# Hyperbolic attention loop: the r products on GpSimd, the gate matmuls in the small bank, one head of four with two roots

## What was changed

The products r go from VectorE (`head_u`) to GpSimd (new `head_r`), which first gathers the reciprocals of k of the group into a small tile `RBG`. The gate matmuls write columns 128 to 511 of the bank `SMALL` in place of `WIDE`, and stand ahead of the scores of head 1. Only head 0 takes two roots; head 1 takes the v pass and one root. On VectorE `head_u` of head 0 moves behind the attention layer norm; on GpSimd `keep_y1` moves behind the adds and the r products.

```diff
-TWO_ROOTS = (0, 1)
+TWO_ROOTS = (0,)
...
+        RBG = sb("recip_k_group", [P, QT, GH])
...
+        GATE = SMALL[:, D:D + HID0]
...
             def ffn_gate(k):
-                pe.wait_ge(S["up_ev"], k + 1)
+                need(pe, "silu_done", k)
                 for c in range(3):
-                    ins = nc.tensor.matmul(WIDE[:, c * P:(c + 1) * P], WG[:, c * P:(c + 1) * P], Y1T[:],
+                    ins = nc.tensor.matmul(GATE[:, c * P:(c + 1) * P], WG[:, c * P:(c + 1) * P], Y1T[:],
...
                     ffn_up(i - 6)
+                    ffn_gate(i - 6)
                 if has(1):
                     scores(i + 1, 1)
-                if has(-6):
-                    ffn_gate(i - 6)
...
+            def head_r(n, j):
+
+                if j == 0:
+                    need(pool, "rb_ready", tiles_by(n + 4), alone=True)
+                    nc.gpsimd.tensor_copy(RBG[:], RB[:, ds((n // QT) % 3 * QT, QT), ds((n % QT) * GH, GH)]).then_inc(S["rbg_ready"], 1)
+                    need(pool, "rbg_ready", n + 1, alone=True)
+                need(pool, "recip_q_ev", 4 * n + j + 1, alone=True)
+                need(pool, f"added_{j}", 16 * n, alone=True)
+                for kt in range(QT):
+                    ins = nc.gpsimd.tensor_scalar(U[:, j, kt * SEQ:(kt + 1) * SEQ], RAS[:, j, :],
+                                                  RBG[:, kt, j:j + 1], 1.0 / EPS, ALU.mult, ALU.min)
+                ins.then_inc(S["r_done"], 1)
...
                         if j > 0:
                             add(i, j)
-                        if j == 1 and has(-6):
-                            keep_y1(i - 6)
-                elif has(-6):
+                if has(1):
+                    for j in range(GH):
+                        head_r(i + 1, j)
+                if has(-6):
                     keep_y1(i - 6)
...
             def head_u(n, j):
-
-                b, g = n // QT, n % QT
-                dve.wait_ge(S["recip_q_ev"], 4 * n + j + 1)
-                if j == 0:
-                    need(dve, "rb_ready", tiles_by(n + 4))
-
-                roots_added(dve, n - 1, j)
-                for kt in range(QT):
-                    ins = nc.vector.tensor_scalar(U[:, j, kt * SEQ:(kt + 1) * SEQ], RAS[:, j, :],
-                                                  RB[:, (b % 3) * QT + kt, ds(g * 4 + j, 1)], 1.0 / EPS, ALU.mult, ALU.min)
-                ins.then_inc(S["r_done"], 1)
...
-                if has(1):
-                    head_u(i + 1, 0)
                 if has(-6):
                     layernorm_attention(i - 6)
                 if has(-6):
                     copy_y1_turned(i - 6)
+                if has(1):
+                    head_u(i + 1, 0)
...
                 if has(1):
                     head_u(i + 1, 3)
+                    head_v(i + 1, 1)
```

More of the change, by code:

```diff
@@ L228, in emit @@
             x_loaded xt_ps xt_ev qkvb_ps qkvb_ev xres_ready ysq_ready m_ready n0_ready newton sn_ready th_ready
-            ball_chain yhat_ready yhsq_ready scal_ready vp_ready rb_ready split_chain qk_ready
+            ball_chain yhat_ready yhsq_ready scal_ready vp_ready rb_ready rbg_ready split_chain qk_ready
             qk_turned_ps recip_q_ps qk_turned_ev recip_q_ev score_ps r_done u_done v_done roots_done added_0 added_1 added_2 added_3 ln_done e_done pv_done first_root vg_ready ot_ev o_ps o_ev
@@ L362, in project_tile @@
                 need(pe, "qkvb_ev", k)
-                need(pe, "silu_done", gated)
+                need(pe, "up_ev", gated)
                 nc.tensor.transpose(PXT, XIN[:], IDF[:]).then_inc(S["xt_ps"], 1)
@@ L447, in ffn_up @@
                 pe.wait_ge(S["y1t_ev"], k + 1)
-                need(pe, "silu_done", k)
+                need(pe, "up_ev", k)
                 need(pe, "qkvb_ev", tiles_by(k + 14))
@@ L788, in silu @@
                 need(act, "down_ps", k)
-                nc.scalar.activation(SG[:], WIDE[:, 0:HID0], ACT.Tanh, scale=0.5).then_inc(S["gate_tanh"], 1)
+                nc.scalar.activation(SG[:], GATE, ACT.Tanh, scale=0.5).then_inc(S["gate_tanh"], 1)
             def spread_rows(k):
@@ L1094, in prologue @@
                     split_scalars(k - 2)
+                for j in range(GH):
+                    head_r(0, j)
             def body(pool, i, has):
@@ L1293, in keep_recip_q @@
                 dve.wait_ge(S["recip_q_ps"], 4 * n + j + 1)
+                need(dve, "r_done", 4 * n - 4 + j + 1)
                 nc.vector.tensor_copy(RAS[:, j, :], BCPV[:]).then_inc(S["recip_q_ev"], 1)
             def head_u(n, j):
-                b, g = n // QT, n % QT
-                dve.wait_ge(S["recip_q_ev"], 4 * n + j + 1)
-                if j == 0:
-                    need(dve, "rb_ready", tiles_by(n + 4))
-                roots_added(dve, n - 1, j)
-                for kt in range(QT):
-                    ins = nc.vector.tensor_scalar(U[:, j, kt * SEQ:(kt + 1) * SEQ], RAS[:, j, :],
-                                                  RB[:, (b % 3) * QT + kt, ds(g * 4 + j, 1)], 1.0 / EPS, ALU.mult, ALU.min)
-                ins.then_inc(S["r_done"], 1)
                 with dve.If(general > 0):
@@ L1386, in finish_silu @@
                 dve.wait_ge(S["gate_tanh"], k + 1)
-                nc.vector.scalar_tensor_tensor(SG[:], SG[:], 1.0, WIDE[:, 0:HID0], ALU.add,
+                nc.vector.scalar_tensor_tensor(SG[:], SG[:], 1.0, GATE, ALU.add,
                                                ALU.mult).then_inc(S["silu_done"], 1)
```

## The program it belongs to

```python
q, k, v = (hyperbolic_project(split_heads(x @ W.T + b)) for W, b in ...)
q = q * sigmoid(radial)
dist2 = q_norm2 + k_norm2_t - 2.0 * qk
denom = maximum((1.0 - q_norm2) * (1.0 - k_norm2_t), EPS)
dist = arccosh(maximum(1.0 + 2.0 * dist2 / denom, 1.0 + EPS)) / (sqrt_c + EPS)
attn = softmax(-dist / sqrt(HEAD_DIM))
x = layernorm(x + (attn @ v) @ Wo.T + bo + x @ Wb.T + bb)
x = layernorm(x + (silu(x @ wg.T) * (x @ wu.T)) @ wd.T)
```

## Baseline

| what | before |
|---|---|
| median of 3 runs | 1867.48 us |
| profiled execution, its own time | 1866.26 us |
| span of its trace | 1864.5 us |
| VectorE busy, share of the span | 1403.3 us, 75% |
| ScalarE busy | 1274.0 us, 68% |
| TensorE busy (matmuls) | 1231.6 us, 66% |
| GpSimd busy | 593.7 us, 32% |
| from 400 to 800 us: VectorE, ScalarE, GpSimd busy | 350.96, 361.71, 137.26 us |
| one ScalarE root over 128x2048, mean | 1.91 us |

### Profiler output for the unedited kernel

How to read it: one execution, slowest core, us unless ns; L and a number is a source line. 1 busy time by engine, 2 the same in 40 slices (tenths; PEclk the granted TensorE clock), 3 DMA queues, 4 the chain that set the end, 5 groups by cost and what they waited for, 6 DMA issues and landing times. The chain is left out here.

```text
span 1864.5 us, 20673 instructions
## 1 busy us (share of the span) xinstructions
PE 1231.6 (66%) x4268; PEld 525.7 (28%) x4268; DVE 1403.3 (75%) x2731; ACT 1274.0 (68%) x1175; POOL 593.7 (32%) x977
## 2 busy tenths in 40 slices
PE   2345665776667676776677665655513988969888
PEld 0111111322222222322232222222312444444534
DVE  5787877888888888888889867773476777868721
ACT  3379999989998999899998989888211323323221
POOL 4323323333333333343334211111155453525400
PEclk9998666667666766676667666776665998989989
DMA  1046646654556456644665455645100000000000
GB/s 34 6 92 137 137 93 133 124 110 93 111 120 131 96 103 122 131 100 98 122 131 105 91 119 118 124 91 106 60 0 1 1 0 12 1 11 0 0 12 12
DMA packets 32149, 143.78 MB, mean 77 GB/s; under 512 B 3808, under 2 KB 14304, under 8 KB 15712
## 3 DMA queue, kind: packets, MB, share of 16 engines
q0 software_dynamic: 18432, 134.23, 35.7%
q1 hardware_dynamic: 13664, 8.94, 1.6%
HBM read 6.84 MB, written 2.10 MB: 5 GB/s over the span
## 5 line engine op out<-in xcount | busy, mean ns | idle before, releaser
L1320 DVE SCALAR_TENSOR_TENSOR u<-scores,u 128x1024 f32<-128x1024 f32 x256 | 301.6, 1220 | 16.7 <-PE scores L403 4.0
L1305 DVE TENSOR_SCALAR u<-recip_q_bc,recip_k 128x512 f32<-128x512 f32 x512 | 241.2, 534 | 66.7 <-DMA v<-u 47.7
L768 ACT ACTIVATE w<-v 128x2048 f32<-128x2048 f32 x128 | 243.5, 1912 | 67.8 <-PE bc_pv L415 67.7
L415 PE MATMUL bc_pv<-w,v_group 128*9 128x512 f32 x1024 | 265.1, 674 | 13.9 <-ACT w L774 13.9
L774 ACT ACTIVATE w<-w,curvature_sb 128x2048 f32<-128x2048 f32 x128 | 245.9, 1992 | 0.4
L636 PE MATMUL scores<-u,qk_rows 128*128 128x512 f32 x512 | 222.7, 597 | 0.0
L403 PE MATMUL scores<-op_q,op_k 64*128 64x512 bf16 x512 | 191.7, 508 | 26.1 <-DVE u L1320 25.5
L1037 POOL DMA_DIRECT2D v<-u x128 | 114.6, 949 | 153.5 <-ACT u L742 113.2
L1329 DVE SCALAR_TENSOR_TENSOR v<-u 128x2048 f32<-128x2048 f32 x64 | 146.3, 2287 | 0.0
L636 PEld LDWEIGHTS scores<-u,qk_rows 128*128 128x128 f32 x512 | 98.6, 193 | 125.3 <-issue 124.4
L742 ACT ACTIVATE u<-u 128x2048 f32<-128x2048 f32 x64 | 122.4, 1912 | 2.0
(11 more groups left out here) (268 smaller groups left out, 2331.5 us busy)
## 6 DMA issues: line engine op xcount, KB each, us to landing
v<-u POOLq DMA_DIRECT2D x128, 1024.0 KB, 7.2
x_in<-in_x SPq DMA_DIRECT2D x32, 64.0 KB, 1.8
qk_rows<-in_h SPq DMA_DIRECT2D x2, 1024.0 KB
out_x<-x_res SPq DMA_DIRECT2D x8, 256.0 KB, 2.2
qk_rows<-in_w SPq DMA_DIRECT2D x3, 256.0 KB
w_qkvb_sb<-in_w_qkvb SPq DMA_DIRECT2D x1, 256.0 KB, 2.6
qk_rows<-in_pos_emb SPq DMA_DIRECT2D x16, 0.3 KB
w<-in_w_gate SPq DMA_DIRECT2D x1, 192.0 KB, 3.2
```

Of the source, the lines that this page charges most:

```text
L415: ins = nc.tensor.matmul(BCPV[32 * j:32 * j + HD + 1, :], VG[:, kt, j, :], W[:, j, kt * SEQ:(kt + 1) * SEQ], start=(kt == 0), stop=(kt == ...
L768: nc.scalar.activation(W[:, j, :], V[:, j, :], ACT.Ln, bias=0.0 if j in TWO_ROOTS else 1.0, scale=1.0 if j in TWO_ROOTS else 2.0).then_inc ...
L1305: ins = nc.vector.tensor_scalar(U[:, j, kt * SEQ:(kt + 1) * SEQ], RAS[:, j, :], RB[:, (b % 3) * QT + kt, ds(g * 4 + j, 1)], 1.0 / EPS, ALU ...
L1320: nc.vector.scalar_tensor_tensor(u, SC[half][:].rearrange("p a b -> p (a b)"), 0.0, u, ALU.max, ALU.mult).then_inc(S["u_done"], 1)
```

## Expected

No engine is full; ScalarE, the busiest, waits for the product with V, which VectorE feeds. Terms 0.4 + 0.1 + about 0.3 make some 0.8 us a step, 25 us over 31 steps: 1892 us, range 1835 to 1935.

## On the chip

The edit cost 30.5% of the run time.

The kernel with the change takes 2437.78 us (median of 4 runs, 2436.39 to 2439.15) against 1867.7 us in the same session: ratio 1.3053, 95% interval 1.303 to 1.3075. That is slower by 570 us, far outside the forecast range.

A forecast was written before the change was run, and what follows sets the result against it.

The forecast's parts named there:

- some 0.8 us a step: Attention loop: 0.4 + 0.1 + about 0.3 us of handovers, 25 us over 31 steps; slower had chance 0.59.
- The duration of r: GpSimd's r products: one estimated at 0.7 us, a little over a same-size copy's 0.61; four are 2.8 us.
- What an r costs: Attention loop: each 0.1 us that r differs moves the step by 0.4 us, or 12 us in all.
- That r stands behind the adds and holds up u of head 0: GpSimd's order: next group's head 0 comes behind all four add issues; its r is there at 821.5, then u follows.
- The rest of the sum: Apart from r's duration: add issues to 817.9, small copy and waits 0.8, u, norms and copy, handovers about 0.3 us.
- its terms of 2.36 and 2.2 us: After r of head 0: u takes 2.36 us, ball norms and copy of the last reciprocal row 2.2 us.
- 826.3: Time when the last reciprocal row's copy frees the bank for the product with V, against 825.87 before.
- The gain of ScalarE's root: ScalarE loses one root of 1.91 us a step; coming through in every step it would give 59 us.
- strongest way to faster: r as quick as the copy, adds issued without backlog: ScalarE's 1.91 us saved every step, about 1808 us; faster 0.30.

## Looking back

### Why the prediction was wrong

**The main cause.** GpSimd needs 1.99 us for each of the r products, 16 of them in a step, and makes them one after the other ahead of work that VectorE waits for. With r put back on VectorE alone, and all other parts of the change kept, the kernel takes 1886 us in place of 2438: 552 of the 570 us. The forecast gave slower the largest chance, 0.59, but for some 0.8 us a step; in the middle of the loop the step grew by 19 us, from 37.55 to 56.55.

**The duration of r: the step that failed first.** The forecast took 0.7 us for one r, "a little over" the 0.61 us of a GpSimd copy of the same size. Measured are 1.99 us, 2.07 from one to the next. A copy and a multiplication with a minimum are not the same instruction on this engine: a copy in the same place took 0.62, one arithmetic step with a factor for each partition 1.55, two steps with constants 1.92, the full r 1.99. The trace of before held a warning, which the forecast passed over for the copy: GpSimd's tensor-scalar operation in the second layer took 1.35 us for only 256 strided elements.

```profile
L1166 POOL TENSOR_SCALAR v_hat<-v 128x256 f32<-128x256 f32 x4 | 5.4, 1352 | 0.6 <-POOL w L1162 0.4
```

The Trainium skill, page "GPSIMD Engine Reference", section "Elementwise — side-by-side cycle accounting", says that a body of up to two operations runs at 1.03 cycles an element, which at the 1.2 GHz of the same page would make an estimated 0.44 us for 512; the 1.99 us here don't agree. The same page of the Trainium skill, section "Engine selection", gives elementwise work to VectorE, and calls GpSimd roughly line-rate with one input. With 1.99 against 0.55 us the traces agree with the first and not with the second.

**What an r costs: the step that failed second.** The forecast said that each 0.1 us of r moves the step by 0.4 us, since only the four r of head 0 stand in the path to the product with V. By that rule an r of 1.99 us gives 1892 + 12.9 x 12 = 2047 us, not 2438. Between r of one arithmetic step and the full r, 0.44 us apart, the step grew from 48.1 to 56.55 us: 1.9 us for each 0.1. All sixteen stand in the path: from one r to the next it is 1.54 and 2.07 us, and sixteen times that difference is the growth of the step. The product with V no longer closes the loop. It closes through GpSimd's own order: VectorE's y_hat releases a square on GpSimd, behind it stand the adds, behind them all r of the next group, then GpSimd's casts and copies and the squares of the next projection, for which VectorE waits 3.0 us before it can make the next y_hat. In the trace that circle is 23.5 us plus 33.05 us of r, 56.55 us, the measured step; with r of one arithmetic step it is again 23.5 us plus 24.6 us of r, the 48.1 us measured. GpSimd is nearly full in it, at work on its list for 52.1 of the 56.55 us. A kernel with the casts and the squares ahead of r was not run.

**That r stands behind the adds and holds up u of head 0: right.** VectorE waits 10.7 us there in each step. With only head 0 left on GpSimd the wait is 11.4 us and the kernel takes 2167 us: u of head 0 starts 14.0 us after y_hat, against 4.9 with r on VectorE, and the rest of VectorE's order moves with it. With all heads on GpSimd the circle above is longer and covers this wait. With only heads 2 and 3 on GpSimd, twice as many products, the kernel takes 2169 us. There the step is again that longer circle, with eight r and a wait of 9.2 us for an accumulating DMA; that the two times are so near is chance. So with part of the products on GpSimd, which is then busy for 174 and 264 of 400 us, the loss goes neither with the number of products nor with how full GpSimd is, but with where a circle passes through them.

**The rest of the sum: too low.** With r replaced by a copy of 0.62 us the forecast's own rule gives 1892 - 0.8 x 12 = 1882 us, 15 us above the kernel before; measured are 1916, which is 49 us above. A slip of addition made the forecast higher, not lower: from r at 821.5 its terms of 2.36 and 2.2 us lead to 826.06 and not to the 826.3 that it went on with, 0.24 us a step. Where the missing 34 us come from is open. VectorE waited 5.2 us a step for r of head 0 in that run, a wait of the kind that was forecast. GpSimd's waits for adds that have not landed (194.7 us), which the forecast left out, stand ahead of the other heads, whose r VectorE hardly waited for.

**The gain of ScalarE's root: not seen.** The forecast's strongest way to faster counted on 1.9 us a step, if r is as quick as the copy and the adds come without backlog. With r as a copy the first condition was met and the second was not, and the kernel was 2.6% slower than before. With r on VectorE the root is gone too, and the kernel is 1% slower than before (1.0088 to 1.0122); but there the added v pass comes on top of VectorE's r. Which of the remaining parts costs these 19 us was not tried.

**The range** of 1835 to 1935 us held, by the forecast's rule, r to 0.36 us more or 0.48 us less, on an instruction for which no row of the same form and size was at hand.

### What to carry to other kernels

Cost an operation on GpSimd only from a row of the same instruction form and size; a copy is no measure of arithmetic, here 0.62 against 1.99 us. When work moves to an engine that is idle two thirds of the time, first add up that engine's whole list, here 52 us for a step of 37.55 before. Where the list fits, its free time is still no answer: look for the place of the work in that engine's order, and ask what stands ahead of it, what that waits for, what stands behind it that another engine needs, and whether the consumer's next result is what releases it. Then count everything in that circle at its full duration.

### What the runs showed of the hardware

GpSimd's tensor-scalar operation takes 1.99 us over 128x512 f32, with almost no spread in the changed kernel (1.989 to 2.015), four times VectorE's 0.48 to 0.55 us; the number of arithmetic steps matters (0.44 us for the second), the source of the factor hardly (0.07 us).

Other GpSimd instructions became slower where they now run beside VectorE's v pass, which reads both its operands from SBUF. In a middle stretch of before and of after, grouped by line (L1011 of before is L1012 of after):

```profile
L1011 POOL CAST qk_rows<-split_r 128x256 f32 x16 | 6.4, 398 | 4.1 <-POOL split_r L1010 4.1
```

```profile
L1012 POOL CAST qk_rows<-split_r 128x256 f32 x16 | 32.6, 2040 | 5.9 <-POOL split_r L1011 5.9
```

The timeline shows the two side by side in the changed kernel:

```profile
1000.89 2.28 DVE L1336 SCALAR_TENSOR_TENSOR v<-u 128x2048 f32<-128x2048 f32 x1
1001.38 2.05 POOL L1012 CAST qk_rows<-split_r 128x256 f32 x1 [0.35 <-POOL split_r L1011]
1003.09 0.28 DVE L1234 COPY x_t<-wide 128x128 f32<-128x128 f32 x1
```

The cast starts 0.5 us after v and ends 0.26 us after it: 0.40 us of work stretched to 2.05 us. Before, the same cast ran beside VectorE's u, which reads one operand from PSUM, and was not stretched:

```profile
832.23 2.36 DVE L1320 SCALAR_TENSOR_TENSOR u<-scores,u 128x1024 f32<-128x1024 f32 x2
...
832.94 0.40 POOL L1011 CAST qk_rows<-split_r 128x256 f32 x1 [0.26 <-POOL split_r L1010]
...
833.98 0.54 POOL L1016 COPY qk_rows<-qk_rows  x2
```

The Trainium skill, page "SBUF — State Buffer", section "Who interferes with whom", says that a VectorE instruction with two SBUF inputs contends with a GpSimd instruction that reads SBUF; the trace agrees.

Two copies of the rows were stretched beside the next v pass, from 0.54 to 2.65 us. Both stand in the circle that sets the step, so an estimated 3.8 us of its 23.5 (1.65 for the cast, 2.11 for the copies) come from this; it was not tried alone.
